# A routed transformer block with adaptive layer norm: rows sorted through DRAM instead of by permutation products

### Which function is being tuned?

```python
mod = (silu(c) @ wmod).reshape(8, 6, 1, 128)        # sa, ca, ga, sb, cb, gb
h = layernorm(x) * (1 + ca) + sa
# routed block, per batch
scores = relu(h @ modr_w1 + b1) @ modr_w2 + b2
topk_scores, topk_idx = top_k(scores, 128)           # 128 of 256 tokens
w = softmax(topk_scores); sorted_idx = sort(topk_idx)
tok = take(h, sorted_idx)
n1 = ln(tok); u, res = split(n1 @ m_in_w)
u = u * conv_w + conv_b; sp = u @ m_xproj_w
y = u * (B(sp).sum(-1) * C(sp)) * silu(res)
tok = tok + y @ m_out_w
n2 = ln(tok); gate = top2 of softmax(n2 @ moe_r_w + moe_r_b)   # 8 experts
tok = tok + sum_e gate_e * (gelu(n2 @ w1_e + b1_e) @ w2_e + b2_e)
routed = h with rows sorted_idx set to tok * w
x = x + ga * routed
# feed-forward with fp4 rounding in blocks of 16, on all 256 tokens
h = layernorm(x) * (1 + cb) + sb
out = x + gb * (fp4(silu(fp4(h) @ fp4(w_gate)) * (fp4(h) @ fp4(w_up))) @ fp4(w_down))
```

### What was edited?

What it does:

- Groups 1 and 2, and half 1 of group 0, are no longer sorted by products. VectorE computes for every token the row of a DRAM buffer (`rows_dram`) to which it belongs (`pos`), POOL scatters the normalised row, its number and the raw row together (257 fp32 values) by indirect DMA, 16 of them, and SP loads them back in order with plain DMAs (`load_sorted`), two for each batch. The 16 gathers go. Half 0 of group 0 is still made by a product, with selectors 128 wide.
- SP issues group 0's and group 1's loads before the store and broadcast of the second half of the modulation rows, group 2's after them.
- VectorE's steps are cut at their links, so that other steps stand between an instruction and the one that reads it. `link` becomes `mark` (raise) and `after` (wait, later). Some buffers are doubled or moved for that.
- All four orders are new, with more filler matmuls in the head (62 there instead of 24).
- The wait for the last stores moves from POOL to SP.

```diff
-            def link(ins):
+            def mark(ins, *name):
                 done[0] += 1
                 ins.then_inc(dve_done, 1)
-                dve.wait_ge(dve_done, done[0])
+                at[name] = done[0]
+
+            def after(*name):
+                dve.wait_ge(dve_done, at[name])
...
+            def load_sorted(g):
+
+                for b in range(GROUPS[g][0], sum(GROUPS[g])):
+                    sp.wait_ge(scattered[b], 16 * HALVES)
+                    for half in range(HALVES):
+                        first = XW if g == 0 and half == 0 else 0
+                        sp.dma_start(sorted_s[:, b, half, first:ROW],
+                                     rows_dram[b * S + half * P:b * S + (half + 1) * P, first:ROW]
+                                     ).then_inc(ld_sorted[b], 16)
+
+            load_sorted(0)
+            load_sorted(1)
             sp.wait_ge(mod_ready, 1)
             sp.dma_start(mod_dram[:, GA * D:], mod_s[:, GA * D:]).then_inc(mod_stored[1], 16)
             sp.wait_ge(mod_stored[1], 16)
...
+            load_sorted(2)
+            sp.wait_ge(stored, 16 * CHS)
...
-                elif kind == "gather":
-                    b0, nb = GROUPS[a]
-                    half, k = divmod(i, nb)
-                    c = (b0 + k) * HALVES + half
-                    pool.wait_ge(row_ix_ready, count_of(DVE, "ix")[("ix", a, half)])
+                elif kind == "scatter":
+                    c = GROUPS[a][0] * HALVES + i
+                    pool.wait_ge(row_to_ready, N_ROW_TO[("pos", a, 3)])
                     nc.gpsimd.indirect_dma_start(
-                        out=xp[:, b0 + k, half, :], out_offset=None, in_=x[:, :],
-                        in_offset=bass.IndirectOffsetOnAxis(ap=row_ix[:, c:c + 1], axis=0)
-                    ).then_inc(gathered[a][half], 16)
+                        out=rows_dram[:, :], out_offset=bass.IndirectOffsetOnAxis(ap=row_to[:, c:c + 1], axis=0),
+                        in_=hx[:, c, :], in_offset=None).then_inc(scattered[c // HALVES], 16)
...
                 elif kind == "fin":
...
+                    if i == 0:
+                        dve.wait_ge(mod_rows[1], 16)
...
+                        else:
+                            for b in range(first, first + tiles):
+                                dve.wait_ge(ld_sorted[b], 16 * HALVES)
+                            last = V.tensor_tensor(fs[:, 0:tiles, :], hp[:, span, 1, 0:D], mod_r[:, span, GA, :], ALU.mult)
+                        mark(last, "gated", a)
+                    elif i == 1:
+                        after("gated", a)
...
                 elif kind == "n1A":
-                    for k in range(nb // 2):
-                        wait_aux_taken(dve, "perm", a, k, 0)
-                    moments(LN[("1", a)], lambda t: hp[:, b0 + t, 0, 0:D], nb)
+                    if i == 0 and a == 0:
+                        wait_aux_taken(dve, "perm", 0, 0, 0)
+                    elif i == 0:
+                        for b in range(b0, b0 + nb):
+                            dve.wait_ge(ld_sorted[b], 16 * HALVES)
+                    moments("1", a, i, lambda t: hp[:, b0 + t, 0, 0:D], nb)
```

More of the change, by code:

```diff
@@ L19 @@
 XW = D + 1
+ROW = XW + D
 INNER = 2 * D
@@ L84 @@
+gu.5.0-1 dn.2.0 up.4.4 hqT.3.0 up.4.5 down.4.3 dn.3.0 down.4.4 up.4.6 down.4.5 up.4.7 down.4.6 h2T.6.0 hqT.4.0
+down.4.7 gu.6.0 dn.4.0 hqT.4.1 spare.5.17 dn.4.1 spare.1.18 h2T.7.0 hqT.5.0 gu.7.0 spare.1.19 dn.5.0 hqT.6.0
+spare.3.20 dn.6.0 hqT.7.0 dn.7.0
 """
 DVE_ORDER = """
-silu.0.0 lnA.0.0 mod.0.0 lnB.0.0 lnC.0.0 lnA.2.0 lnA.1.0 wbc.0.0 lnB.1.0 scol.0.0 lnC.1.0 rank.0.0 wM.0.0 pl.0.0
-lnB.2.0 n1A.0.0 smA.0.0 n1B.0.0 ix.0.1 lnC.2.0 scol.1.0 lnC.2.1 rank.1.0 yA.0.0-1 yB.0.0 pl.1.0 ix.0.0 mix.0.0
@@ new lines @@
+rank.0.0-1 lnC.1.0 pl.0.0 pos.0.0 pl.0.1 wM.0.0 lnB.2.0 pos.0.1-2 n1A.0.0-1 pos.0.3 n1A.0.2 lnC.2.0 n1B.0.0 lnB.2.1
+scol.1.0 eq.1.0 lnC.2.1 rank.1.0-1 yA.0.0 pos.1.0-3 yA.0.1 yB.0.0-1 rank.0.2 smB.0.0 mix.0.0-1 attn.0.0 n2A.0.0-2
+n2B.0.0 smA.0.0-1 wmx.0.0 wsc.0.0 wrc.0.0 wq.0.0 smB.0.1-2 lgA.0.0-2 lgB.0.0-3 smB.0.3-5 n1A.1.0-2 lgB.0.4 wmx.0.1
+scol.2.0 n1B.1.0 lgB.0.5-7 eq.2.0-1 rank.1.2 wsc.0.1 fin.0.0 yA.1.0 bias2.0.0 fin.0.1 finA.0.0 acc.0.0 yA.1.1 yB.1.0-1
+wra.0.0 mix.1.0 finA.0.1-2 wrc.0.1 wq.0.1 wqb.0.0 rank.2.0-1 mix.1.1 attn.1.0 smD.0.0 n2A.1.0 smD.0.1 n2A.1.1-2
@@ new lines @@
+n2B.1.0 pos.2.0-1 fin.0.2 pos.2.2 acc.0.2 fn.0.0 fmx.0.0 fsc.0.0 pos.2.3 smA.1.0 frc.0.0 fq.0.0 smA.1.1 wmx.0.2
+smB.1.0 fin.2.0-1 finA.2.0 wra.0.1 fra.0.0 acc.0.4 lgA.1.0 wqb.0.1 smB.1.1 lgA.1.1-2 lgB.1.0-5 finA.2.1-2 smB.1.2-4
+rank.2.2 acc.0.6 smB.1.5 lgB.1.6-7 smA.2.0-1 wsc.0.2 n1A.2.0-2 n1B.2.0 smD.1.0-1 bias2.1.0 fqb.0.0 acc.1.0 wrc.0.2
+smD.1.2 smD.0.2 wq.0.2 fin.1.0-1 finA.1.0-1 smB.2.0 finA.1.2 fin.1.2 fn.1.0 fin.2.2 fn.2.0 smB.2.1 fmx.1.0 fmx.2.0
+acc.1.2 fsc.1.0 yA.2.0 yB.2.0 yA.2.1 frc.1.0 fq.1.0 yB.2.1 mix.2.0 fra.1.0 wra.0.2 fqb.1.0 wqb.0.2 mix.2.1 attn.2.0
@@ L142, in on_dve @@
 def on_dve(step):
-    return step[0] in ("fq", "fqb", "hq", "hqb", "yo", "out") and step[1] in ON_DVE
+    return step[0] in ("fq", "fqb", "fsb", "hq", "hqb", "hsb", "yo", "out") and step[1] in ON_DVE
 def per_bank(c):
@@ L365, in adaln_kernel @@
         N_H = count_of(DVE, "lnC")
-        N_VEPS = count_of(DVE, "lnA", "n1A", "n2A", "fin")
+        N_ROW_TO = count_of([s for s in DVE if s[2] == 3], "pos")
+        N_VEPS = count_of([s for s in DVE if s[2] == 2], "lnA", "n1A", "n2A", "finA")
         N_RSTD = count_of(POOL, "rsh", "rs1", "rs2", "rsf")
@@ L516, in _ @@
                                          pattern=[[1, P]], channel_multiplier=-1))
[L517 removed]
+            step(nc.gpsimd.affine_select(out=upper[:], in_=upper[:], compare_op=ALU.is_gt, fill=0.5, base=0,
                                          pattern=[[P, HALVES], [-1, S]], channel_multiplier=1))
@@ L876, in _, with quantised, factor_of @@
+            def quantised(q, a, i):
+                if q == "w":
+                    return w_gu_s[:, i, :, :].rearrange("p k d -> p (k d)") if i < 2 else w_dn_s[:]
+                if q == "f":
+                    return ffa[:, a % 2, 0:UNITS[a][3], :].rearrange("p t d -> p (t d)")
+                return hh[:, PAIRS[(a, i)] % 2, 0:width_of(a) * I]
+            def factor_of(q, a):
+                return 0.5 if q == "h" and a not in BY_SILU else 1.0
             for kind, a, i in DVE:
-                if kind in ("lnA", "lnB", "lnC", "scol", "rank", "pl", "smA", "smB", "smC", "n1A", "n1B", "smD", "yA",
-                            "yB", "mix", "attn", "n2A", "n2B", "lgA", "lgB", "bias2", "ix"):
+                if kind in ("lnA", "lnB", "lnC", "scol", "eq", "rank", "pl", "pos", "smA", "smB", "n1A", "n1B", "smD",
+                            "yA", "yB", "mix", "attn", "n2A", "n2B", "lgA", "lgB", "bias2", "ix"):
```

763 lines of the change are left out of this document (425 added, 338 removed).

### Where does the old version spend its time?

The page is one execution under the profiler, slowest core; times in us unless marked ns, Lnnn a source line. Parts: engine busy times, 40 slices in busy tenths (PEclk is TensorE's granted clock), DMA queues, the critical chain, the costliest instruction groups (busy, mean ns, idle before and its releaser), DMA issues.

```text
span 235.0 us, 4459 instructions
## 1 busy us (share of the span) xinstructions
PE 208.9 (89%) x1389; PEld 174.9 (74%) x1389; DVE 189.2 (81%) x619; ACT 140.9 (60%) x381; POOL 88.8 (38%) x115
## 2 busy tenths in 40 slices
...
DMA packets 9126, 12.00 MB, mean 51 GB/s; under 512 B 1184, under 2 KB 5256, under 8 KB 9104
## 3 DMA queue, kind: packets, MB, share of 16 engines
...
...
## 4 chain that ended last, share of the span: by engine, by line
PE 59%; DVE 20%; ACT 8%; issue 5%; DMA 5%; POOL 0%; SPq 0%; DVEq 0%; ACTq 0%
PE up_ps L1171 19%; PE down_ps L1171 19%; PE aux_ps L1171 17%; PE aux_ps L1174 4%; DVE qa L867 2%; DMA mod_dram<-h1T 2%; DMA mod_r<-mod_dram 2%; ACT L765 2%; DVE qa L858 2%; DVE q_am L854 2%; ACT h1T L765 1%; DVE stats L830 1%; DMA hx<-x_dram 1%; DVE qa L868 1%; ACT srow L662 1%
## 5 line engine op out<-in xcount | busy, mean ns | idle before, releaser
L765 ACT ACTIVATE h1T<-up_ps,par 128x256 f32<-128x256 f32 (+1 forms) x160 | 57.0, 436 | 24.2 <-PE up_ps L1171 20.2
L1171 PE MATMUL down_ps<-w_s,h1T 128*128 128x128 f32 x512 | 65.4, 277 | 0.8 <-ACT weigh L712 0.4
L1171 PE MATMUL up_ps<-n2T,w_s 128*128 128x256 f32 (+1 forms) x320 | 64.6, 340 | 1.6 <-ACT h1T L765 1.5
L1171 PEld LDWEIGHTS down_ps<-w_s,h1T 128*128 128x128 f32 x512 | 62.2, 192 | 4.6 <-issue 2.7
L1171 PEld LDWEIGHTS up_ps<-n2T,w_s 128*128 128x128 f32 x320 | 49.6, 191 | 7.3 <-issue 3.0
L534 POOL TENSOR_TENSOR rstd<-veps,half_pow 128x2 f32<-128x2 f32 (+3 forms) x17 | 14.4, 852 | 40.2 <-DVE veps L835 40.2
L588 POOL TENSOR_TENSOR acc<-acc,weigh 128x256 f32<-128x256 f32 x12 | 9.0, 749 | 41.4 <-ACT weigh L712 41.4
L551 POOL DMA_INDIRECT xp<-x_dram,row_ix x16 | 15.9, 996 | 16.7 <-DVE row_ix L974 13.2
L1171 PE MATMUL aux_ps<-w_guT,h2T 128*128 128x352 f32 x64 | 20.9, 459 | 0.0
L1074 DVE SCALAR_TENSOR_TENSOR acc<-down_ps,gate,acc 128x128 f32<-128x128 f32 x40 | 12.9, 346 | 8.2 <-PE down_ps L1171 8.0
L440 POOL TENSOR_TENSOR hq<-qa,q_sc 128x704 f32<-128x704 f32 x7 | 9.7, 1388 | 20.6 <-DVE qa L868 20.5
...
## 6 DMA issues: line engine op xcount, KB each, us to landing
...
mod_r<-mod_dram SPq DMA_DIRECT2D x1, 2048.0 KB, 8.1
...
```

The lines of the kernel that those rows point to most:

```text
L765: last = A.activation(h1T[:, m % 2, hc, 0:n], up_ps[j % UP_BANKS][:, h * n:(h + 1) * n], ACT.Gelu, bias=col("moe_b1", e * HC + hc))
L1171: return nc.tensor.matmul(o, lhsT=l, rhs=r, start=start, stop=stop)
```

### How long did it take before?

| what | value |
|---|---|
| median of three runs | 240.42 us (236.69, 240.42, 240.9) |
| the profiled execution's own time | 236.89 us |
| its span | 235.0 us, 4459 instructions |
| busy PE / DVE / ACT / POOL | 208.9 (89%) / 189.2 (81%) / 140.9 (60%) / 88.8 (38%) us |
| chain that ended last, by engine | PE 59%, DVE 20%, ACT 8%, issue 5%, DMA 5% |
| granted TensorE clock, mean | 0.957 |

### What was predicted before the run?

The prediction took TensorE's work to bound the long middle, between a serial head and a VectorE tail. Its terms, -3.9 + 1.5 + 3.0 - 3.9 - 1.0 - 2.2 = -6.5, gave 230.4, said as 230, range 222 to 239.

### What happened to the run time?

The edit saved 1.9% of the run time.

The changed kernel takes 232.35 us (median of 10 runs, 230.06 to 234.45); the kernel before, run beside it, takes 236.77. The ratio is 0.981, 95% interval 0.977 to 0.985. Forecast were 230, a range of 222 to 239, and 0.62 for faster by over 2%: the time lies inside the range, and the interval has the 2% line in it.

What follows compares the result with a forecast made beforehand.

Steps and rivals of the forecast that it cites:

- Head, -3.9: Stretch up to `up.0.0`: five savings summing to 3.9 us earlier, ends 2.0 and 6.0.
- (a): Head: first two batches' modulation products come ahead of the stored one, one less before the first normalised rows; 1.0 gained.
- (d): Head, selectors to copy: eight product instructions instead of sixteen, fillers may hold the clock; 1.3 gained, 0.6 at low clock.
- (c): Head: group 0's selectors are half as wide; 0.4 us gained.
- (b): Head, VectorE: `scol.0` no longer stands behind `lnB.1`; 0.7 us gained, between nothing and 1.74.
- (e): Head: ScalarE's four group 2 score-row copies go behind the second normalisation's copies; 0.5 us gained, between 0 and 1.57.
- Modulation rows, 3.0: Second-half rows arrive late through SP's queue; VectorE waits 2.1 to 4.6 at `fin.0.0`, TensorE loses 3.0, ends 0 and 5.0.
- Rival 1: Late second-half modulation rows do not hold TensorE, so the 3.0 stay gained: 227.4; chance 0.22.
- Middle, -3.9 and -1.0: Expert stretch: 32 permutation product instructions go from full TensorE, 3.9 gained; TensorE idle time falls, 1.0 gained.
- Rival 2: VectorE's split links give nothing: the tail's 1.5 and the middle's 1.0 go, 232.9; chance 0.16.
- Tail, -2.2: Last unit's VectorE steps: 1.5 from links and 1.8 from a `fin.7` step, 2.2 of 3.3 taken; ends 0 and 4.
- Rival 3: Sorted rows' path through DRAM as slow each way as the first modulation store, 4.57: 237.1, no change; chance 0.13.

Runs made afterwards that it cites:

- no_fill: Changed kernel with 31 filler products of the head left out; 234.31 us, 0.984 of the kernel before.
- first trace: Trace of one execution of the unaltered changed kernel, 234.1 us, longer than the median, in which the clock fell once; span 232.3.
- swap_rank: Changed kernel, SP order modulation rows, group 1's sorted loads, group 0's; plus group 0's ranks ahead of `lnB.1`, selectors ahead of `lnC.1`, sorted product before group 1's transposes; 229.23 us, 0.969.
- rf_up_twice: Changed kernel with the second-half modulation rows ahead of the sorted loads in SP's queue, plus four up steps computed twice; 231.12 us, 0.973.
- rf_scat_late: Changed kernel with second-half modulation rows ahead of sorted loads on SP, plus all four group 1 scatters behind `rs2.0` on POOL; 234.28 us, 0.986.
- second trace: Trace from running the unaltered changed kernel once more, a faster execution, span 228.4; that run measured 231.33 us, 0.981.
- swap_up_twice: Changed kernel, SP order modulation rows, group 1's sorted loads, group 0's; plus four up steps computed twice; 233.58 us, 0.986.
- pool_end: Changed kernel with the final wait for the stores back on POOL; 232.17 us, 0.982.

### Why was the prediction right, and where it was not?

- **Head, -3.9: the sum near by luck, two terms failed, one missing.** Up to the copy of the sorted rows, terms (a) to (d) were to give 3.4 and gave 1.7. What each gave is read from traces; only the fillers of (d) were tried alone.
- **(c) and (d) hold.** The selectors took 1.01 instead of 1.44, and from them to the copy it was 1.3 instead of 2.56: full clock, eight products in 1.13 instead of sixteen in 3.73; the fillers carry it (no_fill).
- **(a) and (b) failed.** Of their 1.7 came 0.15: the mask stood at 20.33 against 20.48 in the earlier trace rows. ScalarE's modulation copies did end earlier, at 7.26 instead of 8.41. But in VectorE's new order the statistics of group 1's rows stand ahead of `lnB.0` and wait for their input, and the first normalised rows began at 8.99 (first trace) instead of 8.45 (before):

```profile
7.81 0.87 DVE L868 BATCH_NORM_STATS2 stats<-hx 128x6 f32<-128x128 f32 x4 [2.15 <-DMA hx<-x_dram]
...
8.99 1.12 DVE L935 SCALAR_TENSOR_TENSOR hx<-hx,mv,mod_r 128x128 f32<-128x128 f32 x4
```

```profile
8.45 1.14 DVE L908 SCALAR_TENSOR_TENSOR hx<-hx,mv,mod_r 128x128 f32<-128x128 f32 x4 [2.16 <-ACT mod_r L631]
```

So the scores came no sooner: VectorE waited 2.41 for the product of `scol.0` and took it at 16.74, where the earlier trace rows has 16.63. `lnB.1` went from ahead of `scol.0` to ahead of the mask, where `lnC.1` had stood; swap_rank, which moves it from there, has the mask at 18.70.
- **Behind the copy.** With group 0's attention signals on time, `up.0.0` stands at 39.70 and 39.83 (rf_up_twice, rf_scat_late), near the 39.5 forecast, because this stretch took 15.8 instead of 17.5, where (e) had 0.5. About 0.4 lies where (e) put it, between the root of the second norm and ScalarE's normalised rows (0.95 instead of 1.36); the other 1.2 was in no term, and no run separates it.
- **The late signals.** In the changed kernel VectorE waited 0.85 and 2.29 for those signals, beside group 1's scatters, and `up.0.0` stands at 40.72 and 42.19. The sentence that failed is the one that costed POOL's order by what `rs2.0` waits for: POOL waited 2.56 for VectorE there in the first trace, so the scatters cost nothing on POOL, but TensorE's signals came late beside them.
- **Start of the experts.** The first `down` came 4.4 after `up.0.0`, 0.8 sooner than before where I had 1.35; the rest of that term was not tried alone.
- **Modulation rows, 3.0: the wait right, its price two-valued.** VectorE waited 3.24 and 2.71 (forecast 2.1 to 4.6) in the place named. It cost TensorE about 4 with the fall of the clock and 1.7 without. Rival 1 is out: the rows do hold TensorE. In the time the order without that wait gained 1.0, with intervals that overlap.
- **Middle, -3.9 and -1.0: mis-sized.** From `up.0.0` to the last expert product TensorE's busy time fell by 1.6 (163.0 to 161.4, second trace): 3.9 went with the products, but some 1.6 came in with steps that used to stand ahead of `up.0.0` (group 2's score transposes 0.65, group 1's rows 0.41, two fillers 0.59), which the sum had left out; the 0.7 between the two I cannot place. Its idle time rose by 2.3 (2.7 to 4.9) where 1.0 was to go: of the 4.9, 1.7 stand behind the modulation rows, 1.0 at 78 us in front of ScalarE's activations, beside group 2's scatters, and 1.1 at 199 in front of a ScalarE copy. TensorE was nearly full in the old order (2.7 idle of 165.7); in the new one a us put on it between 57 and 70 us cost some 0.6 (swap_up_twice).
- **The links: far too low.** Forecast 2.5, measured 9.3 for 153 waits put back into the new order, almost all of it in the middle, where I had 1.0; in the tail it was 0.9, where I had 1.5. Rival 2 is out for the new order; what the links cost in the old one no run shows.
- **Tail, -2.2: too low, by what was not in it.** The last unit's steps took 13.8 us against 15.5 (forecast 13.3), 1.7 of the 2.2, with `fin.7` at 0.94 instead of 2.12. Not in the sum were 1.4 for the final wait on SP, costed at nothing because the same landing is awaited, where POOL's closing step behind that landing is what counts (pool_end), and about 1.1 between the last `hq` and the last landing. There the granted clock was 0.50 from 226 to 230 us before and 1.00 in the second trace, and TensorE's last six products took 0.91 instead of 1.62.
- **Rival 3** is out: `n1A.1` waited 0.28 for its sorted rows in the first trace and not at all in the second, `n1A.2` in neither.
